# When the recurrence's powers and readout are generated, how two states are added and split, and where a slot's transposes stand

## What was changed

GpSimd's `matrices` is divided into `powers` and `readout`. In step `k`, `readout` of channel `k+3` puts its products into slot 0 and its sum into slot 1; `powers` of channel `k+4` puts its products into slot 2 and its sum into slot 3. The sum of scaled and rotated state, the state's high part and its low part are made for old and new in one instruction wherever both exist, over neighbouring places of the buffer. ScalarE's `q_hi_of` goes from slot 2 to slot 1; VectorE's `k_lo_of` and `q_lo_of` stand ahead of the input split in slot 2. On TensorE the input transposes come first in each slot, ahead of the wait for the output buffer and of the direct products. GpSimd's `tables` goes from the end of a step to slot 1.

```diff
--- before.py
+++ after.py
@@ -228,6 +228,11 @@
 
             return min(2 * d + (0 if old else 1), 6)
 
+        def made(k, d):
+
+            p = [place(d, old) for old in handoffs(k, d)]
+            return slice(p[0], p[-1] + 1)
+
         def source(k, d, old):
 
             return (k - 1, 3, False) if old and d == 0 else (k, d - 1, old)
@@ -290,10 +295,10 @@
             for i in range(2):
                 eng.tensor_tensor(products[i][:, 0:n * AR].rearrange("p (a r) -> p a r", r=AR),
                                   hi_b[i], lo_b[i], ALU.mult).then_inc(step_done, 1)
-            yield
+            yield 0
             eng.wait_ge(step_done, steps + 2)
             eng.tensor_tensor(dst, products[0][:, 0:n * AR], products[1][:, 0:n * AR], ALU.add).then_inc(step_done, 1)
-            yield
+            yield 1
 
         def backward(r):
 
@@ -402,14 +407,17 @@
 
             gen_step = sem("gen_step")
 
-            def matrices(h, r, quad):
-
-                for _ in outer(eng, prod, gen_step, h * 6 - 6, backward(r), X, r, AA - 1):
-                    yield
+            def powers(h, r):
+
+                yield from outer(eng, prod, gen_step, h * 6 - 6, backward(r), X, r, AA - 1)
+
+            def readout(h, r, quad):
+
                 eng.wait_ge(gen_step, h * 6 - 3)
                 eng.wait_ge(tables_ready, quad * 2 + 2)
-                for _ in outer(eng, prod, gen_step, h * 6 - 3, Qf[:, r % 2, :], XG, r, AA):
-                    yield
+                for part in outer(eng, prod, gen_step, h * 6 - 3, Qf[:, r % 2, :], XG, r, AA):
+                    if part == 0:
+                        yield
                 eng.wait_ge(gen_step, h * 6)
                 if isinstance(h, int) and h == 1:
                     eng.wait_ge(gen_ready, 1)
@@ -424,47 +432,51 @@
                     eng.wait_ge(first_turned, t + 1)
                     eng.tensor_tensor(lo, UF[:, t % 2, :], hi.bitcast(F32), ALU.subtract).then_inc(splits, 1)
             eng.wait_ge(powers_ready, 4)
-            for _ in matrices(1, 1, 0):
-                pass
+            for part in (powers(1, 1), readout(1, 1, 0)):
+                for _ in part:
+                    pass
 
             def step(k, u, q):
-                def next_state(d, old):
-                    n, p = rotation_no(k, d, old), place(d, old)
-                    eng.wait_ge(scaled, n + 1)
-                    eng.wait_ge(rotated, n * 2 + 2)
+                def next_states(d):
+                    p = slice(0, 1) if d == 0 else made(k, d)
+                    last = rotation_no(k, d, d == 0 or final(k))
+                    eng.wait_ge(scaled, last + 1)
+                    eng.wait_ge(rotated, last * 2 + 2)
                     eng.tensor_tensor(SF[:, p, :], Tr[:, p, :], Zr[:, p, :], ALU.add).then_inc(s_next, 1)
 
-                def state_lo(d, old):
-                    p = place(d, old)
-                    eng.wait_ge(s_hi, state_no(k, d, old) + 1)
+                def states_lo(d):
+                    p = made(k, d)
+                    eng.wait_ge(s_hi, y_no(k, d) + 1)
                     eng.tensor_tensor(S[:, p, 1, :], SF[:, p, :], S[:, p, 0, :].bitcast(F32), ALU.subtract).then_inc(s_split, 1)
 
                 if first(k):
                     arguments(1)
-                generated = iter(())
-                if exists(k, 3):
-                    if not first(k):
-
-                        eng.wait_ge(splits, group_no(k - 2, 4) + (SPLIT_CREDIT + 1))
-                    else:
-                        eng.wait_ge(splits, PROLOGUE_GROUPS.index((True, 0)) + (SPLIT_CREDIT + 1))
-                    quad = 0 if first(k) else QUADS - 1 if q is None else q if u == 0 else q + 1
-                    generated = matrices(k + 3, (u + 3) % UNROLL, quad)
+                quad = 0 if first(k) else QUADS - 1 if q is None else q if u == 0 else q + 1
+                if first(k):
+                    eng.wait_ge(splits, PROLOGUE_GROUPS.index((True, 0)) + (SPLIT_CREDIT + 1))
+                    for _ in powers(2, 2):
+                        pass
                 for d in range(4):
-                    for old in handoffs(k, d):
-                        if old or d > 0:
-                            next_state(d, old)
-                    next(generated, None)
-                    for old in handoffs(k, d):
-                        state_lo(d, old)
-                    if d < 2:
+                    if handoffs(k, d) and not (first(k) and d == 0):
+                        next_states(d)
+                    if exists(k, 3) and d == 0:
+                        generated = readout(k + 3, (u + 3) % UNROLL, quad)
+                        next(generated)
+                    if exists(k, 4) and d == 2:
+                        eng.wait_ge(splits, PROLOGUE_GROUPS.index((True, 1)) + (SPLIT_CREDIT + 1) if first(k)
+                                    else group_no(k - 1, 4) + (SPLIT_CREDIT + 1))
+                        generated = powers(k + 4, u)
+                        next(generated)
+                    if handoffs(k, d):
+                        states_lo(d)
+                    if exists(k, 3) and d == 1:
                         next(generated, None)
-                    if d == 1:
-                        next(generated, None)
+                    if d == 1 and u == 0 and q is not None:
+                        tables(q + 1)
                     if d == 1 and u == 2 and q is not None:
                         arguments(q + 2)
-                if u == 0 and q is not None:
-                    tables(q + 1)
+                    if exists(k, 4) and d == 3:
+                        next(generated, None)
 
             each_step(eng, step)
 
@@ -549,19 +561,20 @@
                         elif u >= 2:
                             eng.wait_ge(lam_ready, quad_of(q) * 4 + (LAM_FIRST + 2 if u == 3 else LAM_FIRST))
                     else:
-                        eng.wait_ge(s_next, rotation_no(*source(k, d, old)) + 1)
-                    for half in (slice(0, N), slice(N, P)):
-                        other = slice(N, P) if half.start == 0 else slice(0, N)
+                        s_k, s_d, _ = source(k, d, old)
+                        eng.wait_ge(s_next, y_no(s_k, s_d))
+                    for half, other in ((slice(0, N), slice(N, P)), (slice(N, P), slice(0, N))):
                         eng.activation(Zr[half, p, :], SF[other, src, :], ACT.Copy, scale=lam[other, r, 1:2]).then_inc(rotated, 1)
 
-                def state_hi(d, old):
-                    if d == 0 and not old:
+                def states_hi(d):
+                    places = made(k, d)
+                    if d == 0 and not final(k):
                         eng.wait_ge(s_first, k + 2)
-                    else:
-                        eng.wait_ge(s_next, rotation_no(k, d, old) + 1)
+                    if not (d == 0 and first(k)):
+                        eng.wait_ge(s_next, y_no(k, d))
                     if not first(k):
                         eng.wait_ge(y_ready, y_no(k, 0) + 1 if d == 3 else y_no(k - 1, d + 1) + 1)
-                    eng.activation(S[:, place(d, old), 0, :], SF[:, place(d, old), :], ACT.Copy).then_inc(s_hi, 1)
+                    eng.activation(S[:, places, 0, :], SF[:, places, :], ACT.Copy).then_inc(s_hi, 1)
 
                 if not first(k):
                     eng.wait_ge(y_ready, y_no(k - 1, 1) + 1)
@@ -572,12 +585,12 @@
                     if exists(k, 2):
                         for g in INPUT_GROUPS[d]:
                             split_hi(group_no(k, g), group_no(pk, g) % 2, u_hi(g, (u + 2) % UNROLL))
-                    if d == 2 and exists(k, 3):
+                    if handoffs(k, d):
+                        states_hi(d)
+                    if d == 1 and exists(k, 3):
                         if not first(k):
                             eng.wait_ge(y_ready, y_no(k - 1, 3) + 1)
                         q_hi_of(k + 3, (u + 3) % UNROLL)
-                    for old in handoffs(k, d):
-                        state_hi(d, old)
                     if d == 3 and exists(k, 3):
                         split_hi(group_no(k, 4), group_no(pk, 4) % 2, TPK[:, (u + 3) % UNROLL, 0, CH:])
                     for piece in table_pieces(k, u, d, q):
@@ -823,12 +837,12 @@
                         decay_scalars(q + 1, slice(0, UNROLL - 1))
                     if d == 3 and u == 3 and q is not None:
                         decay_scalars(q + 1, slice(UNROLL - 1, UNROLL))
+                    if d == 2 and exists(k, 3):
+                        k_lo_of(k + 3, (u + 3) % UNROLL)
+                        q_lo_of((u + 3) % UNROLL)
                     if exists(k, 2):
                         for g in INPUT_GROUPS[d]:
                             u_lo(group_no(k, g), group_no(pk, g) % 2, g, (u + 2) % UNROLL)
-                    if d == 2 and exists(k, 3):
-                        k_lo_of(k + 3, (u + 3) % UNROLL)
-                        q_lo_of((u + 3) % UNROLL)
```

(9 more changed lines are left out.)

## The program it belongs to

```python
dtA = A * dt[:, None]
P = dtA[:, :, None] * jnp.arange(length, dtype=jnp.float32)
Cs = Cc * (jnp.exp(dtA) - 1.0) / A
K = 2.0 * jnp.einsum('hn,hnl->hl', Cs, jnp.exp(P)).real
...
y = jnp.fft.irfft(u_f * k_f, n=n)[..., :Lq]
y = y + u_m * D[:, None]
x = x + y * mask[:, None, :]
```

## Where the time went without the edit

| what | value |
|---|---|
| time, median of 3 (lowest to highest) | 1785.05 us (1784.86 to 1788.16) |
| the profiled execution's own time | 1788.03 us |
| its span in the profile | 1786.3 us |
| mean granted TensorE clock of the core | 0.999 |
| chain that ended last: PE, issue, DVE, POOL, ACT | 24%, 21%, 20%, 15%, 14% |
| busy share of the DMA engines in a slice, after the start | 4 to 5 tenths |

### Profiler output for the unedited kernel

The page is one execution under the profiler, slowest core; times in us unless marked ns, Lnnn a source line. Parts: engine busy times, 40 slices in busy tenths (PEclk is TensorE's granted clock), DMA queues, the critical chain, the costliest instruction groups (busy, mean ns, idle before and its releaser), DMA issues.

```text
span 1786.3 us, 48909 instructions
## 1 busy us (share of the span) xinstructions
PE 1642.6 (92%) x12804; PEld 1573.5 (88%) x12804; DVE 1274.6 (71%) x3351; ACT 1365.2 (76%) x3605; POOL 1388.5 (78%) x2947
## 2 busy tenths in 40 slices
PE   3999999999999999999999999999999999999998
PEld 2889898888898898988988988988989889889888
DVE  6677776777776777767777767777677777677775
ACT  3777777778777777777777777777777777777776
POOL 4787787787788777878877887778788778878775
PEclk9999999999999999999999999999999999999999
DMA  2355555565455444545544554445455445545554
GB/s 88 117 183 167 179 175 176 179 174 176 167 185 181 170 173 177 184 162 185 177 174 161 189 186 161 182 171 182 161 186 184 165 167 185 183 161 185 171 180 155
DMA packets 81186, 306.60 MB, mean 172 GB/s; under 512 B 10897, under 2 KB 48402, under 8 KB 48530
## 3 DMA queue, kind: packets, MB, share of 16 engines
q1 hardware_dynamic: 81170, 306.42, 50.6%
HBM read 167.90 MB, written 138.48 MB: 172 GB/s over the span
## 4 chain that ended last, share of the span: by engine, by line
PE 24%; issue 21%; DVE 20%; POOL 15%; ACT 14%; DVEq 2%; DMA 2%; POOLq 1%; ACTq 1%; SPq 0%
PE ps_y L846 14%; POOL state_f L435 5%; ACT state_rotated L555 5%; DVE state_scaled L795 4%; PE ps_split L872 4%; DVE readout L723 4%; POOL state L440 4%; PE ps_old L846 2%; DVE u1lo L715 2%; ACT toeplitz_proj_k L516 2%; POOL readout_f L295 2%; POOL prod L291 2%; PE ps_new L846 2%; DVE u2lo L715 2%; DVE red L610 2%
## 5 line engine op out<-in xcount | busy, mean ns | idle before, releaser
L555 ACT ACTIVATE state_rotated<-state_f,lam 64x128 f32<-64x128 f32 x1536 | 614.6, 400 | 39.2
L435 POOL TENSOR_TENSOR state_f<-state_scaled,state_rotated 128x128 f32<-128x128 f32 x768 | 350.4, 471 | 242.8 <-DVE state_scaled L795 211.8
L440 POOL TENSOR_TENSOR state<-state_f,state 128x128 fp32r<-128x128 f32 x896 | 428.6, 497 | 104.4 <-ACT state L564 104.4
L846 PE MATMUL ps_y<-readout,state 128*128 128x256 f32 x2688 | 422.2, 288 | 1.7 <-POOL state L440 1.6
L564 ACT ACTIVATE state<-state_f 128x128 fp32r<-128x128 f32 x896 | 248.0, 306 | 202.4 <-POOL state_f L435 191.2
L846 PEld LDWEIGHTS ps_y<-readout,state 128*128 128x128 f32 x2688 | 371.1, 190 | 12.4 <-POOL state L440 2.2
L808 DVE COPY_PREDICATED x<-mask,ps_y 128x512 f32<-128x512 uint8 x508 | 373.6, 735 | 9.8 <-issue 3.5
L872 PE MATMUL ps_split<-ident,x 128*128 128x128 f32 x2048 | 312.6, 281 | 19.2 <-DVE toeplitz_proj_k L715 12.5
L872 PEld LDWEIGHTS ps_split<-ident,x 128*128 128x128 f32 x2048 | 218.6, 142 | 36.2 <-DVE toeplitz_proj_k L715 29.7
L846 PE MATMUL ps_y<-toeplitz_proj_k,u0hi 128*128 128x256 f32 (+1 forms) x1024 | 183.8, 272 | 0.8 <-DMA toeplitz_proj_k<-k_pad 0.8
L846 PE MATMUL ps_y<-toeplitz_proj_k,u3hi 128*128 128x256 f32 (+1 forms) x1024 | 183.4, 271 | 0.0
(11 more groups left out here) (172 smaller groups left out, 3696.9 us busy)
## 6 DMA issues: line engine op xcount, KB each, us to landing
x<-in_x SPq DMA_DIRECT2D x128, 1024.0 KB, 5.4
out<-x SPq DMA_DIRECT2D x127, 1024.0 KB, 4.4
toeplitz_proj_k<-k_pad SPq DMA_DIRECT2D x256, 128.0 KB, 4.1
k_pad<-toeplitz_proj_k SPq DMA_DIRECT2D x128, 32.0 KB, 2.0
out<-x SPq DMA_DIRECT2D x1, 640.0 KB, 4.6
out<-x SPq DMA_DIRECT2D x3, 128.0 KB, 2.2
c_in<-in_L_cond_C SPq DMA_DIRECT2D x1, 64.0 KB
k_pad<-zero SPq DMA_DIRECT2D x1, 64.0 KB, 11.4
```

The lines of the kernel that those rows point to most:

```text
L435: eng.tensor_tensor(SF[:, p, :], Tr[:, p, :], Zr[:, p, :], ALU.add).then_inc(s_next, 1)
L440: eng.tensor_tensor(S[:, p, 1, :], SF[:, p, :], S[:, p, 0, :].bitcast(F32), ALU.subtract).then_inc(s_split, 1)
L555: eng.activation(Zr[half, p, :], SF[other, src, :], ACT.Copy, scale=lam[other, r, 1:2]).then_inc(rotated, 1)
L846: ins = eng.matmul(dst, lhs[i == 2], rhs[i == 1], start=first and i == 0, stop=i == 2, skip_group_check=True)
```

## A guess before measuring

TensorE, busy 1642.6 of 1786.3 us, was taken as the bound, leaving about 144 us idle to win; 1785 - 90 + 17 gives 1712 us, with 8 in 10 between 1675 and 1765.

## On the chip

The kernel now needs 12.3% more time.

| | us, median (lowest to highest) |
|---|---|
| before | 1785.10 (1784.86 to 1788.16) |
| changed | 2005.76 (2003.85 to 2008.99) |
| ratio, with 95% interval | 1.1234 (1.1213 to 1.1254) |

The account below looks back on a forecast made before the run.

Parts of the forecast that it names:

- moves the chain ahead of that wait forward: Readout products, ScalarE's high part and VectorE's low part come earlier, each gain exceeding the transposes' usual lateness of 0.15 to 0.7 us.
- TensorE's wait of 103.2 us for the split readout: Powers' transposes (line 864) wait for VectorE's readout split; 9.7 us stays at the start, about 90 us is taken off.
- What comes back on TensorE: Second transposes wait for the matrices group's low part, state products for unsplit states: 0.1 to 0.2 us a step, 13 to 25 us.
- The way to the other side: GpSimd's powers' products ahead of slot 2's low parts delay slot 3's products while second transposes stall: about 1805 us; slower 0.09.
- The pairs: On GpSimd, one 256-wide sum should take about 0.74 us where a pair of 128-wide ones takes 0.87.

## Looking back

### Why the prediction was wrong

The forecast was 1712 us, between 1675 and 1765, and 0.87 for faster. The time is 2005.76 us.

**The main cause.** The change moves ScalarE's high part of the readout to the end of slot 1, ahead of slot 2's rotations, but GpSimd finishes the readout only after the low parts of slot 1's states, which need ScalarE's high parts of the same states. In 126 of the 128 steps ScalarE stands 1.94 us (244.5 us in all) for a readout that cannot be there yet, and the rotations of slot 2, on which the recurrence goes on, stand behind it. With GpSimd's sum of the readout moved into slot 0 and nothing else altered, the wait goes and the time falls from 2005.76 to 1804.11 us: 91% of the loss. With ScalarE's high part put back into slot 2 instead, the wait goes as well, and the kernel takes 1846.82 us.

**The step that failed** is the sentence that the change "moves the chain ahead of that wait forward", with ScalarE's high part "in slot 1 instead of 2" as one of its gains. It took an earlier place in an engine's program for an earlier time. It did not ask when the operand arrives, nor what stands behind the instruction meanwhile. The timeline of the kernel before could have told it, here a slot 1 (start, duration, engine, line, what):

```profile
903.64 1.26 POOL L291 TENSOR_TENSOR prod<-xg_tab,y_tab 128x272 f32<-128x272 f32 x2
...
904.15 0.50 ACT L564 ACTIVATE state<-state_f 128x128 fp32r<-128x128 f32 x2
...
904.86 0.88 POOL L440 TENSOR_TENSOR state<-state_f,state 128x128 fp32r<-128x128 f32 x2
...
905.69 0.79 POOL L295 TENSOR_TENSOR readout_f<-prod 128x272 f32<-128x272 f32 x1
...
906.65 0.19 POOL L416 TENSOR_TENSOR readout_f<-readout_f,dcol 128x1 f32<-128x1 f32 x1 [0.17 <-POOL readout_f L295]
```

ScalarE was done with slot 1's high parts at 904.65 us, and the readout was complete at 906.84 us, 2.19 us later. Of what GpSimd does in between, the change takes away the end of the products (0.21 us, until the low parts start at 904.86) and shortens the low parts from 0.88 us to about 0.74, the price that the prediction gives to one instruction of twice the width. The low parts, the sum and the term of D stay behind ScalarE's high parts. That leaves a wait of about 1.84 us a step by this estimate, and 1.94 was measured.

**TensorE's wait of 103.2 us for the split readout** was read rightly: it fell to 12.4 us, of which 9.7 are the start's. But the 90 us taken off for it were counted as time won, as if TensorE went on setting the end. The chain gives TensorE 0% after the change. Even with the readout's sum in slot 0, where ScalarE's wait is gone and TensorE's is 12.5 us, the chain has GpSimd at 46% and TensorE at 4%. Removing a wait on one engine wins its length only as long as no other engine has become later.

**What comes back on TensorE** was put at 13 to 25 us over the run, for second transposes that come too soon (they wait for the low part of the matrices group) and for states not yet split. This term was much too small. In the changed kernel the two waits are 70.7 and 148.0 us. A part of that is a sign of the late recurrence, but much remains with the readout's sum in slot 0. The waits of the kernel before, and then of that kernel (us in total, times, longest):

```profile
PE ps_split L872 <- DVE toeplitz_proj_k L715: 12.5, 59, 0.6
...
PE ps_y L846 <- POOL state L440: 1.6, 3, 0.5
```

```profile
PE ps_y L860 <- POOL state L450: 63.5, 67, 2.1
PE ps_split L886 <- DVE toeplitz_proj_k L728: 51.4, 65, 1.3
...
PE ps_split L878 <- DVE readout L736: 12.5, 2, 9.8
```

There 101 us have come back against the 91 us that went, and TensorE is idle for 147 us (1802.3 less 1655.0 busy), where it was 144 us before. The idle time has moved to other waits. The transposes' own wait is not what costs most in the changed kernel, though: with the transposes alone put back to their old places it is 0.9 us, and that kernel takes 2110.64 us, 105 us more. What their place is worth without ScalarE's wait, no run shows.

**The way to the other side** was named as the powers' products, which would hold up slot 2's low state parts and so TensorE's products of slot 3, with 1805 us. The trace of the changed kernel has this hold-up: in one step the high parts end at 1015.22 us, GpSimd is at the powers' products until 1015.94, the low parts start at 1015.89, and TensorE waits 0.48 us; nearly all of the 148.0 us lie at slot 3. But it did not make the 2005.76 us: with these products left in place and the readout's sum in slot 0, 91% of the loss is gone. Moving the products behind slot 3 in that kernel won nothing either; it went from 1804.11 to 1833.83 us. That 1804.11 us is close to the 1805 us of this rival may be chance; no run shows that it comes by this way.

**The pairs** were rightly seen as shorter: a sum of 128x256 takes 736 ns on average in the changed kernel, where a pair of 128x128 in a row took 0.87 us before. With single instructions the kernel with the readout's sum in slot 0 takes 1826.73 us, 22.6 more.

**Why nothing is won even without the wait** is only partly settled. With the sum in slot 0 the kernel is 1.1% slower than before; with the split of the readout back at its old places on ScalarE and VectorE it is 2.4% slower. In both traces the tables stand out, which moved from the end of a step into slot 1 because powers for the next four channels are now wanted in slot 2 of the same step: the state sum behind them starts 1.89 and 3.58 us (medians of 31 steps) after its rotations have ended. The kernel before has idle time behind its tables too: ScalarE's, at the states that follow them, is 31.0 us there, and 62.9 and 96.3 us in these two. The lengths of the steps in the traces (medians, from ScalarE's first rotation of one step to that of another) point the same way. With the sum in slot 0, the step with the tables and the one behind it take 27.2 us together, against 26.4 before, and the other two of each four steps 27.6 us, against 28.1. No run moved the tables alone, so their share of the time is argued from the trace, not shown.

### What to carry to other kernels

Before you move an instruction to an earlier place in an engine's program, look up when its operand is complete and what follows it: an engine with a fixed order makes everything behind it as late as that operand. Look above all for a ring, where the operand comes from an engine that itself waits for this one. When every engine's busy share falls and the time rises, read the waits from the top for one that appears once in every step; it is 1.94 us times the steps here, and moving its producer told more than undoing the change.

### What the runs showed of the hardware

TensorE was busy 108 us longer on the same products (1750.9 against 1642.6 us), and its granted clock fell in places: four transposes that take 0.60 us at 1008 us take 1.11 us at 1035 us. The windows of the changed kernel around one pause (busy us of PE, PEld, DVE, ACT, POOL, then the granted clock, DMA share and GB/s):

```profile
1031.00:1032.00 1.00, 0.00 (x0) 0.00 (x0) 0.97 (x3) 0.95 (x4) 1.00 (x3) 1.00 0.00 0
...
1034.00:1035.00 1.00, 0.70 (x4) 0.30 (x2) 0.51 (x1) 0.95 (x3) 0.95 (x2) 0.50 0.00 0
...
1037.00:1038.00 1.00, 1.00 (x10) 1.00 (x10) 0.98 (x3) 0.95 (x3) 1.00 (x3) 1.00 1.01 426
```

TensorE stood for 2.61 us up to 1032.79, and soon after the granted clock was 0.50 (1.2 GHz, the lower of its two levels); at 1037 it was 1.00 again. Over the whole changed kernel it was 0.948, over the kernel before 0.999. With TensorE off the chain (0%) and the clock back at 0.996 when the sum stands in slot 0, this looks like a result of the loss and not its cause; no run separated the two.
